# New order for the finishes of the statistics, the last query product, and the outputs of tiles 12 to 15

## What was changed

The chain that finishes a group's statistics is cut in four parts (part 0 the aggregates and the seed, parts 1 to 3 a Newton step each, the last with the shift). In the two stages with keys and queries the parts go to three successive steps, or one step later than they stood, and not in one piece. The finish of tiles 14 and 15 is spread over steps 3 to 6 of the state of sequence 1. In the tail the finishes stand behind the next output tile and silu and not ahead of them. The query product of tile 15 moves from step 15 to the place behind product_out(10). The turns of tiles 14 and 15 of the outputs go to steps 9 and 12 of the state; silu of tile 15 goes behind the state, and its instructions on ScalarE stand ahead of the normalisation of tiles 16 and 17. The turns of the queries 14 and 15 use one PSUM bank each (banks 2 and 0) where both used bank 7. No arithmetic is taken out.

```diff
--- before.py
+++ after.py
@@ -375,7 +375,7 @@
 
             def turned_q_in_place(n):
                 act.wait_ge(s["eqT1_ps"], n + 1)
-                copy(eq[:, n, :], ps[:, TB if n < T - 2 else YTB, :], "eqT1_ok")
+                copy(eq[:, n, :], ps[:, TB if n < T - 1 else KB, :], "eqT1_ok")
 
             def normalise_y(m):
                 act.wait_ge(s["y_norm"], nth_chunk(YC, m // T, m % T))
@@ -511,20 +511,20 @@
             zm_high(1, 1)
             exp_k(1, 1)
             ek_high(1, 1)
+            exp_q(1, T - 1)
             h_high(HT)
             scale_shift(HT + 1)
-            exp_q(1, T - 1)
 
             def last_outputs(n):
-                if n == 0:
+                if n == 2:
                     h_high(HT + 1)
-                if n == 3:
+                if n == 7:
                     normalise_y(HT + 2)
                     normalise_y(HT + 3)
-                if n in (4, 6):
-                    scale_shift(HT + n // 2)
-                if n in (5, 7):
-                    h_high(HT + n // 2)
+                if n == 9:
+                    scale_shift(HT + 2)
+                if n == 11:
+                    h_high(HT + 2)
 
             state_steps(1, last_outputs)
             sums_out(1)
@@ -532,6 +532,8 @@
 
             turned_q_in_place(T - 2)
             turned_q_in_place(T - 1)
+            scale_shift(HT + 3)
+            h_high(HT + 3)
             normalise_y(T)
             normalise_y(T + 1)
             scale_shift(T)
@@ -583,15 +585,17 @@
                 if t >= 5:
                     h_low(t - 5)
                     add_bias(t - 5)
+                if t == T - 1:
+                    h_low(HT - 1)
                 q_shift(1, t)
-            h_low(HT - 1)
             add_bias(HT - 1)
-            for m in range(HT, T):
+            for m in range(HT, T - 1):
                 h_low(m)
 
             pool.wait_ge(s["g_ps"], 2 * T)
             for m in range(HT, T - 1):
                 add_bias(m)
+            h_low(T - 1)
             for m in range(T, 2 * T):
                 h_low(m)
                 add_bias(m - 1)
@@ -621,27 +625,27 @@
 
                 of = slice(0, tiles)
                 here()
-                carry()
-                for t in range(tiles):
-                    link(dve.bn_aggr(st["mv"][:, t, :], st["raw"][:, t, :]))
+                if k == 0:
+                    carry()
+                    for t in range(tiles):
+                        link(dve.bn_aggr(st["mv"][:, t, :], st["raw"][:, t, :]))
+                    here()
+                    link(dve.tensor_scalar(st["v"][:, of], st["mv"][:, of, 1], EPS, None, ALU.add))
+                    here()
+                    link(dve.tensor_scalar(st["bits"][:, of], st["v"][:, of].bitcast(U32), 1, None, ALU.logical_shift_right))
+                    here()
+                    link(dve.tensor_scalar(st["y"][:, of], st["bits"][:, of], -1.0, float(RSQRT_SEED), ALU.mult, ALU.add))
+                    return
+                root = st["y"][:, of].bitcast(F32) if k == 1 else r
+                link(dve.tensor_tensor(st["b"][:, of], st["v"][:, of], root, ALU.mult))
                 here()
-                link(dve.tensor_scalar(st["v"][:, of], st["mv"][:, of, 1], EPS, None, ALU.add))
+                link(dve.scalar_tensor_tensor(out=st["a"][:, of], in0=st["b"][:, of], scalar=-0.5, in1=root, op0=ALU.mult, op1=ALU.mult))
                 here()
-                link(dve.tensor_scalar(st["bits"][:, of], st["v"][:, of].bitcast(U32), 1, None, ALU.logical_shift_right))
-                here()
-                link(dve.tensor_scalar(st["y"][:, of], st["bits"][:, of], -1.0, float(RSQRT_SEED), ALU.mult, ALU.add))
-                root = st["y"][:, of].bitcast(F32)
-                for k in range(3):
+                link(dve.scalar_tensor_tensor(out=r, in0=st["a"][:, of], scalar=1.5, in1=root, op0=ALU.add, op1=ALU.mult))
+                if k == 3:
                     here()
-                    link(dve.tensor_tensor(st["b"][:, of], st["v"][:, of], root, ALU.mult))
-                    here()
-                    link(dve.scalar_tensor_tensor(out=st["a"][:, of], in0=st["b"][:, of], scalar=-0.5, in1=root, op0=ALU.mult, op1=ALU.mult))
-                    here()
-                    link(dve.scalar_tensor_tensor(out=r, in0=st["a"][:, of], scalar=1.5, in1=root, op0=ALU.add, op1=ALU.mult))
-                    root = r
-                here()
-                dve.scalar_tensor_tensor(out=shift, in0=st["mv"][:, of, 0], scalar=-1.0, in1=root,
-                                         op0=ALU.mult, op1=ALU.mult).then_inc(s[done], 1)
+                    dve.scalar_tensor_tensor(out=shift, in0=st["mv"][:, of, 0], scalar=-1.0, in1=r,
+                                             op0=ALU.mult, op1=ALU.mult).then_inc(s[done], 1)
 
             def xst_of(b, c):
 
...
@@ -680,9 +685,10 @@
                     elif t == 3 and b:
                         x_masked(b, c)
 
-            def x_part_end(b, n, at=2):
-                if n % NT == at and n // NT + 2 < len(XC[b]):
-                    x_finish(b, n // NT + 2)
+            def x_part_end(b, n):
+
+                if n // NT + 2 < len(XC[b]):
+                    x_finish(b, n // NT + 2, ((), (0,), (1, 2), (3,))[n % NT])
 
             def zT_low(b, n):
                 dve.wait_ge(s["zT_hi_ok"], T * b + n + 1)
...
@@ -897,21 +904,23 @@
             q_add(0, 2)
             q_top(0, 2)
             x_part(0, 1)
+            x_part_end(0, 1)
             x_masked(0, 0)
             x_masked(0, 1)
+            x_part_end(0, 2)
             for n in range(3, T):
                 if n + 1 < T:
                     zT_low(0, n + 1)
                 x_part(0, n)
+                x_part_end(0, n)
+                if n % NT == 3 and n // NT + 2 < len(XC[0]):
+                    x_masked(0, n // NT + 2)
                 if n == T - 2:
                     dve.wait_ge(s["wv_ok"], NB)
                 k_tile(0, n)
                 if n < T - 2:
                     q_add(0, n)
                     q_top(0, n)
-                if n % NT == 3 and n // NT + 2 < len(XC[0]):
-                    x_part_end(0, n, 3)
-                    x_masked(0, n // NT + 2)
                 if n == 3:
                     dve.wait_ge(s["sig_ok"], 1)
                     dve.scalar_tensor_tensor(out=semb_t[:], in0=semb_t[:], scalar=1.0, in1=cols[:, COND:MASK],
@@ -969,7 +978,8 @@
                     zT_low(1, t + 1)
                 if t >= 5:
                     silu(t - 5)
-                x_part(1, t)
+                if t % NT < 3:
+                    x_part(1, t)
                 k_tile(1, t)
                 if t < T - 1:
                     q_add(1, t)
@@ -979,20 +989,22 @@
                     y_raw(t)
                     y_finish(t)
                 x_part_end(1, t)
+                if t % NT == 3:
+                    x_part(1, t)
                 if t == 1:
                     condition_scale()
 
             keys_top(1)
+            y_raw(T - 1)
+            silu(HT - 1)
+            masked_z(1, 0)
+            k_less_max(1, 0)
+            out_tile(HT - 2)
+            k_less_max(1, 1)
+            zm_low(1, 0)
             q_add(1, T - 1)
+            ek_low(1, 0)
             q_top(1, T - 1)
-            y_raw(T - 1)
-            masked_z(1, 0)
-            silu(HT - 1)
-            out_tile(HT - 2)
-            k_less_max(1, 0)
-            zm_low(1, 0)
-            k_less_max(1, 1)
-            ek_low(1, 0)
             masked_z(1, 1)
             k_less_max(1, 2)
             masked_z(1, 2)
@@ -1002,12 +1014,12 @@
             ek_low(1, 1)
 
             def last_outputs(n):
-                if n == 0:
+                if n == 1:
                     silu(HT + 1)
-                if n == 1:
-                    y_finish(T - 1)
-                if n in (4, 6):
-                    silu(HT + n // 2)
+                if 3 <= n < 7:
+                    y_finish(T - 1, (n - 3,))
+                if n == 10:
+                    silu(HT + 2)
 
             state_steps(1, last_outputs)
             att_blocks(1)
@@ -1018,6 +1030,7 @@
             y_tile(T + 1)
             y_raw(T + 1)
             y_finish(T + 1)
+            silu(HT + 3)
             y_tile(T + 2)
             y_raw(T + 2)
             out_tile(HT)
@@ -1029,20 +1042,21 @@
             out_tile(HT + 1)
             y_tile(T + 4)
             y_raw(T + 4)
+            out_tile(HT + 2)
             y_tile(T + 5)
-            out_tile(HT + 2)
             y_raw(T + 5)
             y_tile(T + 6)
             y_raw(T + 6)
-            y_finish(T + 6)
             for m in range(T, 2 * T):
                 out_tile(m - 1)
                 if m + 2 < 2 * T:
                     silu(m + 2)
+
+                if m + 6 < 2 * T:
+                    y_finish(m + 6)
                 if m + 7 < 2 * T:
                     y_tile(m + 7)
                     y_raw(m + 7)
-                    y_finish(m + 7)
```

(38 more changed lines are left out.)

## What the kernel has to compute

```python
xn = _ln(x, ln_w, ln_b)
q = softmax(xn @ Wq + bq, over the 64 numbers of a head)
k = softmax(xn @ Wk + bk + (1.0 - src_mask) * -1000000.0, over the tokens)
v = (xn @ Wv + bv) * src_mask
att = einsum('bnhd,bnhl->bhdl', k, v)
y = einsum('bnhd,bhdl->bnhl', q, att).reshape(b, t, d)
scale, shift = split(silu(emb) @ W_emb + b_emb)
hh = _ln(y, ln2_w, ln2_b) * (1.0 + scale) + shift
return x + silu(hh) @ W_out + b_out
```

## Where the time went without the edit

| what | before |
|---|---|
| time, median of 3 runs (lowest to highest) | 510.24 us (510.15 to 513.07) |
| the profiled execution, its own time | 512.37 us |
| its span | 510.5 us |
| PE busy in the span | 471.0 us (92%) |
| DVE busy | 365.2 us (72%) |
| ACT busy | 264.6 us (52%) |
| POOL busy | 125.4 us (25%) |
| PE share of the chain that ended last | 69% |
| DVE share of that chain | 17% |

### Profiler output for the unedited kernel

One profiled execution on the slowest core, in us unless ns is written; L12 is line 12 of the kernel. 1 busy time (PEld: TensorE's weight loads), 2 busy tenths in 40 slices (PEclk: granted clock), 3 DMA queues, 4 the chain that ended last, 5 costly groups with the idle time before them and its releaser, 6 DMA issues.

```text
span 510.5 us, 7297 instructions
## 1 busy us (share of the span) xinstructions
PE 471.0 (92%) x2478; PEld 374.1 (73%) x2478; DVE 365.2 (72%) x893; ACT 264.6 (52%) x487; POOL 125.4 (25%) x106
## 2 busy tenths in 40 slices
PE   4998999999899989999999999998799979888987
PEld 2676776876688678878888888886578667676765
DVE  6699776686878747888685676759968348776643
ACT  4243333232787322355566555648898217366773
POOL 0013311120100001013343222344111201544655
PEclk9999999999999989999999999998999999999989
DMA  8991111111222211011121213211320001322444
GB/s 286 362 342 42 42 41 38 47 40 64 82 84 88 78 42 40 4 42 62 42 83 42 83 43 124 74 52 50 115 105 0 1 1 62 111 97 84 124 152 137
DMA packets 23093, 43.50 MB, mean 85 GB/s; under 512 B 1992, under 2 KB 2064, under 8 KB 23056
## 3 DMA queue, kind: packets, MB, share of 16 engines
q1 hardware_dynamic: 21968, 40.93, 23.8%
q10 hardware_dynamic: 1088, 2.10, 1.2%
HBM read 34.64 MB, written 8.39 MB: 84 GB/s over the span
## 4 chain that ended last, share of the span: by engine, by line
PE 69%; DVE 17%; ACT 6%; issue 5%; DMA 1%; POOL 0%; DVEq 0%; ACTq 0%
PE ps L1053 18%; PE ps L1055 17%; PE ps L1054 17%; PE ps L1058 8%; PE ps L1215 4%; PE ps L1146 1%; DVE xst_raw L611 1%; ACT ps L394 1%; DVE kf L810 1%; DVE qs L710 1%; DVE yst_raw L611 1%; ACT x_in L308 1%; DVE qmax L715 1%; DVE kf L746 1%; ACT kf L382 1%
## 5 line engine op out<-in xcount | busy, mean ns | idle before, releaser
L559 POOL TENSOR_TENSOR qs<-qs,qmax 128x512 f32<-128x512 f32 x32 | 35.2, 1099 | 203.1 <-DVE qmax L715 203.1
L1053 PE MATMUL ps<-wk_hi,zT_hi 128*128 128x512 f32 x128 | 54.3, 424 | 2.3 <-DVE kf L696 2.2
L1053 PE MATMUL ps<-ek_hi,zm_hi 128*128 128x512 f32 x128 | 50.8, 397 | 4.4 <-DVE ek_lo L751 3.7
L1053 PE MATMUL ps<-wq_hi,zT_hi 128*128 128x512 f32 x128 | 52.6, 411 | 0.3 <-DVE qs L710 0.3
L1054 PE MATMUL ps<-wk_lo,zT_hi 128*128 128x512 f32 x128 | 51.3, 401 | 0.0
L1055 PE MATMUL ps<-wk_hi,zT_lo 128*128 128x512 f32 x128 | 51.2, 400 | 0.0
L1055 PE MATMUL ps<-wq_hi,zT_lo 128*128 128x512 f32 x128 | 50.6, 395 | 0.0
L1054 PE MATMUL ps<-wq_lo,zT_hi 128*128 128x512 f32 x128 | 50.5, 395 | 0.0
L1055 PE MATMUL ps<-ek_hi,zm_lo 128*128 128x512 f32 x128 | 49.9, 390 | 0.0
L1054 PE MATMUL ps<-ek_lo,zm_hi 128*128 128x512 f32 x128 | 49.9, 390 | 0.0
L572 POOL TENSOR_TENSOR res<-res,bo_all 128x512 f32<-128x512 f32 x32 | 41.9, 1311 | 32.3 <-PE ps L1055 19.9
(11 more groups left out here) (210 smaller groups left out, 1158.8 us busy)
## 6 DMA issues: line engine op xcount, KB each, us to landing
x_in<-in_x_dram SPq DMA_DIRECT2D x32, 512.0 KB, 3.5
res<-in_x_dram SPq DMA_DIRECT2D x32, 256.0 KB, 2.8
out_dram<-res SPq DMA_DIRECT2D x32, 256.0 KB, 2.0
y<-in_L_cond_Wk_dram ACTq DMA_DIRECT2D x2, 512.0 KB, 5.0
kf<-in_L_cond_Wq_dram ACTq DMA_DIRECT2D x1, 1024.0 KB, 8.1
eq<-in_L_cond_W_out_dram SPq DMA_DIRECT2D x1, 1024.0 KB, 8.4
wv_mod<-in_L_cond_Wv_dram SPq DMA_DIRECT2D x1, 1024.0 KB, 10.6
eq<-in_L_cond_W_emb_dram SPq DMA_DIRECT2D x4, 256.0 KB, 10.1
```

The lines of the kernel that those rows point to most:

```text
L559: pool.tensor_tensor(q_heads, q_heads, qmax[:].unsqueeze(2).broadcast_to([P, H, DH]), ALU.subtract).then_inc(s["q_shift"], 1)
L1053: pe.matmul(o, a[0], bb[0], start=start, stop=False)
```

## On the chip

Faster: a run takes 2.7% less time than it did.

| | time, median | lowest to highest |
|---|---|---|
| before | 510.19 us | 509.73 to 513.07 |
| changed | 496.96 us | 496.49 to 498.31 |

The ratio is 0.9733, with a 95% interval of 0.9693 to 0.9774: the changed kernel is 2.7% faster, 13.2 us by the medians. The profiled execution of the changed kernel took 496.72 us, with a span of 494.9 us.

What follows compares the result with a forecast made beforehand. TensorE, busy 92% of the span, was taken as the bound, with only its gaps to win: 3.0 + 2.4 + 1.8 - 1.5 + 1.3 + 0.8 + 3.0 - 1.5 = 9.3 of 510.2 us. Forecast 501 us, range 496.5 to 506.5.

Steps and rivals of the forecast that it cites:

- the low clock behind a gap: After the gap before product_out(11): clock granted at 0.91 over 20 us, counted as won without the gap, 1.8 us.
- what would close that gap: Before product_out(11): the moved query product, 12 matmuls, covers TensorE's 2.43 us gap, 2.4 us won.
- the largest term: Tail: with finishes behind the output tile, about half of 6.1 us of output-tile waits won, 3.0 us.
- Finishes in parts in the two stages of keys and queries: Stages with keys and queries: most of 5.8 us of waits for turned tiles and evicted keys go, 3.0 us won.
- The junction between the second stage and the last state: Between second stage and last state: gap covered 2.4 us, clock won 1.8 us, step 15's cover lost 1.5 us.
- lost cover in step 15: Step 15: without the moved query product the turns there may wait, 1.5 us lost.
- The finish of tiles 14 and 15 in parts: Last state: cutting the chain wins 1.3 us of the 2.26 us gap behind this finish; VectorE stays tighter.
- Two banks for the last query turns: Turns of the two last queries: two banks take away a 0.78 us wait, 0.8 us won.
- Tile 15 ahead of the tail's normalisations: Tail's start: tile 15's ScalarE work and silu stand ahead of the first normalisations, 1.5 us lost.
- The rival: Passes, tail, junction: late normalised tiles and tile 15 eat the gain, about 511 us; chance of within 1%: 0.21.

## Looking back

### Why the prediction was right, and where it was off

The direction was right and the time lay in the range, but only 0.5 us inside its fast end: 496.96 us against a forecast of 501 with a range of 496.5 to 506.5. One step failed as a mechanism (the low clock behind a gap, counted as time won), one rested on a wrong reason (what would close that gap), and the largest term was less than half of what it measured. That the total came as near as it did is partly luck, as terms that were too large made up for some of what was missing. The main cause of the gain is the order of VectorE in the tail. With that order alone the kernel took 505.51 us against 510.72, and with it put back the changed kernel took 504.45 us where it has 496.96. The stretch from product_out(16) to the last product is 70.42 us in the old order with the clock at full rate, 63.50 in the new: 6.9 us of some 13.

How it works is seen in VectorE's timeline of the kernel before, around one finish:

```profile
467.54 0.69 DVE L611 BATCH_NORM_STATS2 yst_raw<-kf 128x6 f32<-128x512 f32 x1
468.28 0.18 DVE L626 BATCH_NORM_AGGREGATE ps<-yst_raw 128x2 f32<-128x6 f32 x1
...
471.05 0.16 DVE L643 SCALAR_TENSOR_TENSOR y_shift<-ps,y_r 128x3 f32<-128x3 f32 x1
471.13 0.69 DVE L836 TENSOR_TENSOR res<-ps,res 128x512 f32<-128x512 f32 x1
```

with TensorE behind it:

```profile
471.97 0.47 PE L1053 MATMUL ps<-wo_hi,wk_hi 128*128 128x512 f32 x1 [1.32 <-DVE res L836]
```

and of the changed kernel around the same finish:

```profile
457.00 0.68 DVE L843 TENSOR_TENSOR res<-ps,res 128x512 f32<-128x512 f32 x1
457.59 0.68 DVE L837 SCALAR_TENSOR_TENSOR th<-th,ps 128x512 f32<-128x512 f32 x1
458.19 0.19 DVE L631 BATCH_NORM_AGGREGATE ps<-yst_raw 128x2 f32<-128x6 f32 x1
...
460.96 0.16 DVE L647 SCALAR_TENSOR_TENSOR y_shift<-ps,y_r 128x3 f32<-128x3 f32 x1
461.04 0.21 DVE L812 RECIPROCAL rec<-ps 128x8 f32<-128x8 f32 x1
```

The finish takes 2.9 us either way. In the old order, an output tile that TensorE had long made stood behind it, and TensorE, which has two banks for output tiles, waited for its bank. In the new order the output tile goes first; behind the finish comes the next y tile, and from product_out(16) on no wait of TensorE is put down to VectorE any more. The finish is 14 or more links of 0.16 to 0.2 us, each on three numbers a partition, with starts 0.20 us apart. The Trainium skill (VectorE: DVE Perf Modes, section The DRAIN you can't avoid) says that the next VectorE instruction starts only when the pipe of the one before is empty, that one which is not held starts earlier, and that a semaphore between them costs nothing on top. For instructions this small the trace of the kernel before differs on the last point: four of 0.15 us each with no wait between them (the masked factors and shifts, 184.34 to 184.55 us) start 0.07 us apart, where the links, which wait for one another, start 0.20 us apart. Those four do not all depend on each other, and no run here took the semaphores out of the chain.

Point by point, in the order of the forecast's sum:

- Finishes in parts in the two stages of keys and queries, forecast 3.0 us: 1.9 us with that part alone (508.86 against 510.72). Mis-sized: the forecast put all 5.8 us of waits for turned tiles and keys down to a finish in one piece, and with that part alone 4.1 us of them stay. 1.5 us of these, at the start of the second stage, never stood behind a finish: VectorE was idle for 3.70 us there until ScalarE's high part came. The second stage itself, 148.5 us from its first to its last y product, had nothing to win.
- The junction between the second stage and the last state (from product_y(15) to the first product_g), forecast 2.4 + 1.8 - 1.5 = 2.7 us: 2.47 us, 14.58 to 12.11. The sum came out, but the reason given for its first term did not, and its second was not time, as the next point shows. The forecast had the moved query product cover the gap of 2.43 us. With that product moved and no other engine reordered the gap grew to 5.08 us and the kernel took 517.28 us against 512.56; with all of the change but that product the gap shrank to 1.03 us. So the moved product is not what removes most of the gap; by the order of their instructions it is that silu of tile 11 and its low part no longer stand behind the last query on VectorE and GpSimd. The product on top of that gave 1.8 us in one pair of profiles, over junction and state together, of which 1.1 us stood in a stretch at the low clock; the timed runs don't tell the two apart. The 1.5 us for lost cover in step 15 is there as forecast: a new wait of 1.56 us for y.
- The clock behind that gap, forecast 1.8 us within the line above: this step failed. product_out(11) took 4.60 us before and 3.05 after, 1.55 us less, and from 351.8 to 355.1 us of the trace before the clock was granted at 0.50 (1.2 of 2.4 GHz). But TensorE was not the limit there. From 344.80 us to the end of the gap at 366.56 VectorE was idle once for more than 0.15 us, for 0.33 us, and step 1 of the state started as soon as VectorE's low part of the keys was done:

```profile
355.51 0.69 DVE L836 TENSOR_TENSOR res<-ps,res 128x512 f32<-128x512 f32 x1 [0.33 <-PE ps L1055]
...
356.72 1.79 DVE L751 TENSOR_TENSOR ek_lo<-kf,ek_hi 128x512 fp32r<-128x512 f32 x1
```

```profile
358.57 0.50 PE L1053 MATMUL ps<-ek_hi,zm_hi 128*128 128x512 f32 x1
```

  So at full clock TensorE would have come earlier and waited at that step, as it does in the changed kernel (the 1.32 us at 354.38), and at most 0.33 us could be won. Timed runs fit: one execution of the kernel before had a mean clock of 0.999, too high for such a stretch (3.3 us at half clock in 509 us make 0.997), and took 510.65 us; the eight at 0.996 took 509.85 to 512.0. The low clock does go with the gap. In all four profiles with a gap of 2.4 us or more there (the kernel before, and it with the tail's order alone, with the two stages' finishes alone and with the moved query product alone) a low stretch began within the gap or that product. In the three with the product in the gap and the other engines reordered (the changed kernel, it with the tail's order put back, and the kernel before with only the part from step 15 to the tail's start changed) none did. The Trainium skill (TensorE: Matmul & The Clock Gate, section HAM oscillation) says that waits for DMA inside a kernel can bring the clock back to half rate, so that the next work starts cold. The traces agree that a low stretch came behind these gaps, though for other engines' work, and in three of the four it began 0.7 to 1.1 us into the product and not at its start.
- The finish of tiles 14 and 15 in parts, forecast 1.3 us: the state went from 49.60 to 47.29 us, 2.3 us. Mis-sized: the forecast had part of the gap of 2.26 us ahead of step 3 stay, and left out the waits of 0.83 us (for a normalised tile, whose turn moved to step 9) and 0.71 us behind it. All three went. The 1.32 us that TensorE waits in the changed kernel are new and stand at step 1, the place that the low clock had covered before. So junction and state are best read together: 64.18 us before, 59.40 after, 4.8 us won by the order of the engines where 2.4 + 1.8 - 1.5 + 1.3 = 4.0 us were forecast. No run has the finish in parts, the moved turns or the new silus by themselves, so what each of them took is argued from the places of the waits.
- Two banks for the last query turns, forecast 0.8 us: 0.5 us, since a wait of 0.30 us for their copies took its place.
- The tail, forecast 3.0 us: 6.9 us. This is the term that was most mis-sized, and by itself it is as large as the difference between 9.3 and 13.2 us. The forecast had TensorE wait for normalised tiles in place of output tiles, and give half back. It gave back nearly nothing. In a profile of the old tail at full clock (the run with the two stages' finishes alone) TensorE waits 6.1 us for output tiles and 3.4 for normalised ones; with the new order 3.5 us for normalised ones and nothing else: 6.0 us less. The rest, 0.9 us, fits what three fewer interruptions cost beyond their idle time: behind a gap the first matmul starts only when the last one has ended, where in a row it starts some 0.17 us sooner, and the next follows after 0.3 us where 0.23 is the pace; that is argued, not isolated.
- Tile 15 ahead of the tail's normalisations, forecast 1.5 us lost: 0.7 us (22.81 to 23.49 us from product_y(16) to product_out(16)). Only a part of the delay on ScalarE reached TensorE.

In sum 1.9 + 2.5 + 2.3 + 0.5 + 6.9 - 0.7 = 13.4 us, mostly by stretches of the profiles, against 13.2 by the medians and 13.6 (11.5 to 15.7) by the ratio. The rival, a gain that the later normalised tiles eat up, fell with the tail's order alone: 505.51 against 510.72 us.

### What to carry to other kernels

Where an engine with an in-order program runs a long chain of small instructions, look at what stands behind it: put first what the bottleneck engine waits for (here the add that frees a bank), and the chain behind it, as long as the chain's own reader has slack; here that reader's waits rose only from 3.4 to 3.5 us. When work is moved on one engine, move its partners on the others too: the same product moved alone cost 5 us, and with VectorE and GpSimd reordered it cost nothing. Before a stretch at the low clock is counted as time, look at whether another engine sets the pace there: here 1.55 us of longer matmuls were worth at most 0.33 us. To size such a change, take every wait by its place and ask which instruction stood ahead of its releaser; a row of totals mixes waits that the change touches with some that it doesn't.

### What the runs showed of the hardware

A gap of 2.4 us or more ahead of product_out(11) was followed each time (four of four profiles) by a stretch at half clock, in which the product of 12 matmuls behind it took 4.6 to 4.9 instead of 3.05 us. That this is no rule by length alone the same profiles show: the gap of 2.2 to 2.3 us in the state, some 16 us later, was followed by none in any of the four, and the gap of 2.2 us near the tail's end by one in three of five profiles, where it cost only 0.4 to 0.5 us, since a wait of 0.85 us for ScalarE behind it went in turn. Nor is it certain for the first gap, as the execution of the kernel before with a mean clock of 0.999 has no room for it. Gaps of 1.03, 1.27 and 1.33 us within ten us were followed by one in the one profile that has them; a single gap of 1.56 us and one of 1.32 us, 15 us apart, were not. In the first stage gaps of 1.5 and 1.2 us within two us of each other were followed by one in one of four profiles. Other low stretches came and went with the execution, as the one at the start of the second stage, which stands in two of the eight profiles and costs 1.5 us. Two executions of the same kernel differ by that much, so for stretches that no low clock falls in a stretch-by-stretch comparison says more than their medians.

Four VectorE instructions on 2 to 4 numbers a partition, with no wait between them, started 0.07 us apart; links of the same size that wait for one another started 0.20 us apart.
